# The first expert layer's opening: keys copied earlier, two GpSimd jobs placed inside the rounds, unread products, and gates that enter one unit later

## The diff under test

`WEIGH0` begins at unit 3 in place of unit 2, so the loops over units begin at 3 and three units are computed before the first gate product. ScalarE copies the keys before the statistics of the second normalisation. `keys_low` and `par_low` of the late parameters move on GpSimd from before the rounds to behind the splits of experts 2 and 3. Fourteen products that nobody reads stand before the transposes. VectorE takes `gate0(0)` one step earlier.

```diff
-WEIGH0 = {2: (0,), 3: (1,), 4: (2,), 5: (3,), 6: (4,), 7: (5,), 8: (6, 7), 9: (8,), 10: (9,), 11: (10,), 12: (11,),
-          13: (12,), 14: (13,)}
+FIRST_WEIGHED = 3
+WEIGH0 = {3: (0,), 4: (1,), 5: (2,), 6: (3, 4), 7: (5,), 8: (6, 7), 9: (8,), 10: (9,), 11: (10,), 12: (11,), 13: (12,),
+          14: (13,)}
...
             split0_down(1)
-            keys_low()
-            pool.wait_ge(par_hi_ready, 2)
-            par_low(NEARLY, NSPLIT)
-            pool.wait_ge(par_lo_ready, 2)
             for r in range(2, E0):
                 split0_up(r)
                 split0_down(r)
+                if r == 2:
+                    keys_low()
+                if r == 3:
+                    pool.wait_ge(par_hi_ready, 2)
+                    par_low(NEARLY, NSPLIT)
+                    pool.wait_ge(par_lo_ready, 2)
...
-            ln_std(2, 0, NT)
-            full_then_high(1, 1)
-
             for g in range(GROUPS):
                 act.wait_ge(k_psum, g // 2 * 2 + 2)
...
+            ln_std(2, 0, NT)
+            full_then_high(1, 1)
             act.preload_act_table(ACT.Silu)
...
+            gate0(0)
             step(dve.tensor_tensor(comb0[:, :, :], first0[:, :, :], second0[:, :, :], ALU.add))
-            gate0(0)
...
             dve.tensor_tensor(parts0[:, :, 2, :], rest, parts0[:, :, 1, :], ALU.subtract).then_inc(parts0_ready, 1)
+            gate0(1)
             dve.wait_ge(combT0_psum, 1)
             dve.tensor_copy(combT0[:, :], bank[6].bitcast(BF16)[0:3 * E0, :]).then_inc(combT0_ready, 1)
 
-            gate0(1)
-            for u in range(2, UNITS0 - 1):
+            gate0(2)
+            for u in range(FIRST_WEIGHED, UNITS0 - 1):
                 for i, v in enumerate(WEIGH0[u]):
...
+            for _ in range(14):
+                mm(bank[7], par_hi[:, 0:P], par_hi[:, 0:HALF], start=True, stop=True)
             transpose_rows(NT + B)
...
             a0(0)
             places()
             b0(1)
+            a0(1)
+            b0(2)
             turn_comb0()
-            a0(1)
-            for u in range(2, UNITS0):
+            a0(2)
+            for u in range(FIRST_WEIGHED, UNITS0):
                 for v in WEIGH0.get(u, (UNITS0 - 2, UNITS0 - 1)):
                     gates0(v)
                 b0(u)
```

## The program it belongs to

```python
x = x + _L0_xattn_ref(ctx_1024, _layernorm(x), conv_w, conv_b, 256, 256, 4)    # a strided convolution and shifted rows
x = x + _L0_ffn_ref(_layernorm(x), router_w, router_b, W, V, W_out)            # 8 experts, the best 2 of each row
x = x + _L1_xattn_ref(_layernorm(x), ctx_1024, ctx_1024, Wq, bq, Wk, bk, ...)  # 16 heads over 77 keys
x = x + _L1_ffn_ref(_layernorm(x), router_w, expert_bias, w_gate, w_down, ...) # 160 experts, the best 8

# inside _L0_ffn_ref
router_logits = x_flat @ router_w.T + router_b
top_vals, top_ids = jax.lax.top_k(router_logits, TOP_K)
top_probs = jax.nn.softmax(top_vals, axis=-1)
for e in range(N_EXPERTS):
    tok, slot = jnp.nonzero(top_ids == e, size=CAPACITY, fill_value=(N, 0))
    w = probs_pad[tok, slot][:, None]
    xin = x_pad[tok]
    a = xin @ W[e]
    b = xin @ V[e]
    y = a * (b * jax.nn.sigmoid(b)) @ W_out[e]
    out = out.at[tok].add(y * w)
```

## Baseline

| | |
|---|---|
| time, median of 3 (lowest to highest) | 432.86 us (430.48 to 433.47) |
| the profiled execution | 431.72 us |
| its span | 429.9 us |
| mean granted TensorE clock | 0.956 |
| TensorE busy | 385.9 us (90%) |
| VectorE busy | 356.7 us (83%) |
| ScalarE busy | 276.1 us (64%) |
| GpSimd busy | 131.9 us (31%) |

### Its profile

One profiled execution on the slowest core, in us unless ns is written; L12 is line 12 of the kernel. 1 busy time (PEld: TensorE's weight loads), 2 busy tenths in 40 slices (PEclk: granted clock), 3 DMA queues, 4 the chain that ended last, 5 costly groups with the idle time before them and its releaser, 6 DMA issues.

```text
span 429.9 us, 5329 instructions
## 1 busy us (share of the span) xinstructions
PE 385.9 (90%) x1694; PEld 284.1 (66%) x1694; DVE 356.7 (83%) x500; ACT 276.1 (64%) x422; POOL 131.9 (31%) x112
## 2 busy tenths in 40 slices
PE   0587999999587988899999999999999999999995
PEld 0475777776354433756877677777887788878883
DVE  3987887877876566775999999998899889989996
ACT  1460644654358573577777768877888787867762
POOL 3435055742004099223133213321332243210000
PEclk9958999999978699699999999999999999999999
DMA  6301111202000013117985599759995789951721
GB/s 189 134 0 37 39 39 38 74 17 100 0 0 2 0 49 101 49 40 161 211 214 134 136 228 219 173 146 204 221 212 147 159 216 226 208 123 55 178 63 50
DMA packets 25691, 49.34 MB, mean 115 GB/s; under 512 B 2223, under 2 KB 6343, under 8 KB 25663
## 3 DMA queue, kind: packets, MB, share of 16 engines
q1 hardware_dynamic: 24375, 47.46, 45.7%
q10 hardware_dynamic: 1288, 1.53, 1.2%
HBM read 47.97 MB, written 1.02 MB: 114 GB/s over the span
## 4 chain that ended last, share of the span: by engine, by line
PE 65%; DVE 18%; issue 6%; DMA 5%; ACT 3%; SPq 1%; ACTq 1%; DVEq 0%
PE psum L1242 19%; PE psum L1243 17%; PE psum L1244 17%; DMA raw<-w_in 3%; PE psum L1432 2%; PE psum L1463 2%; DVE values_room L1198 2%; DVE stats L861 1%; DVE nmax L1058 1%; SPq L450 1%; DVE xn L873 1%; DVE stacks L1202 1%; DVE hw L1198 1%; PE psum L1404 1%; PE psum L1339 1%
## 5 line engine op out<-in xcount | busy, mean ns | idle before, releaser
L1242 PE MATMUL psum<-xT_hi,w_hi 128*128 128x512 f32 x224 | 94.5, 422 | 3.0 <-ACT k L677 1.3
L1243 PE MATMUL psum<-xT_lo,w_hi 128*128 128x512 f32 x224 | 89.6, 400 | 0.0
L1244 PE MATMUL psum<-xT_hi,w_lo 128*128 128x512 f32 x224 | 89.3, 399 | 0.0
L1202 DVE TENSOR_TENSOR stacks<-hw,stacks 128x1024 fp32r<-128x1024 f32 x40 | 53.1, 1327 | 6.9 <-ACT stacks L805 6.4
L1242 PEld LDWEIGHTS psum<-xT_hi,w_hi 128*128 128x128 f32 x224 | 42.7, 191 | 22.5 <-issue 5.4
L805 ACT ACTIVATE stacks<-hw 128x1024 fp32r<-128x1024 f32 x40 | 42.2, 1056 | 12.5 <-DVE hw L1198 12.5
L1244 PEld LDWEIGHTS psum<-xT_hi,w_lo 128*128 128x128 f32 x224 | 42.8, 191 | 10.2
L1243 PEld LDWEIGHTS psum<-xT_lo,w_hi 128*128 128x128 f32 x224 | 42.9, 191 | 8.1 <-issue 0.2
L507 POOL TENSOR_TENSOR w_hi<-raw,const 128x512 fp32r<-128x512 f32 (+1 forms) x21 | 23.4, 1113 | 64.6 <-PE psum L1244 38.9
L543 POOL TENSOR_TENSOR h_all<-raw,h_all 128x512 fp32r<-128x512 f32 x12 | 20.9, 1742 | 68.7 <-ACT h_all L823 68.7
L540 POOL TENSOR_TENSOR w_lo<-raw,w_hi 128x512 fp32r<-128x512 f32 x15 | 25.9, 1725 | 51.4 <-ACT w_hi L814 51.4
(11 more groups left out here) (263 smaller groups left out, 839.9 us busy)
## 6 DMA issues: line engine op xcount, KB each, us to landing
raw<-w_in SPq DMA_DIRECT2D x20, 512.0 KB, 4.1
turned<-gate_dram SPq DMA_DIRECT2D x20, 512.0 KB, 7.1
more_room<-gate_dram SPq DMA_DIRECT2D x20, 512.0 KB, 7.7
gate<-gate_dram SPq DMA_DIRECT2D x20, 512.0 KB, 8.6
raw<-w_in SPq DMA_DIRECT2D x8, 384.0 KB, 3.1
resid<-x SPq DMA_DIRECT2D x1, 512.0 KB, 4.3
gate_dram<-gate_rows SPq DMA_DIRECT2D x1, 480.0 KB, 3.7
par<-split_in ACTq DMA_DIRECT2D x1, 464.0 KB, 8.4
```

Source lines behind the costliest of these rows:

```text
L1202: dve.tensor_tensor(h1_lo[w % NH1], weighed[w % NHW], h1_hi[w % NH1].bitcast(F32), ALU.subtract)\
L1242: mm(dst, wh, rh, start=start, stop=False)
L1243: mm(dst, wh, rl, start=False, stop=False)
L1244: return mm(dst, wl, rh, start=False, stop=stop)
```

## Expected

TensorE was taken to bound the first expert layer from 38 us on. Stalls of 4.8 and 4.9 plus 2.8 us half clock, less 7 gained in the opening, gave about 5 us slower: 438.0 us, range 434.0 to 441.5.

## Measured

The kernel now needs 2.2% more time.

| | before | after |
|---|---|---|
| time, median of 4 (lowest to highest) | 431.78 us (430.48 to 433.47) | 441.72 us (440.13 to 449.16) |
| ratio after to before, 95% interval | | 1.022 (1.017 to 1.028) |

The kernel became slower by about 2%, some 9.5 us. A later measurement of the same pair gave 1.029 (1.021 to 1.037).

What follows compares the result with a forecast made beforehand.

Steps and rivals of the forecast that it cites:

- the mechanism: Expert rounds: down products one unit later leave GpSimd's split chain uncovered, stalling TensorE; loss 12.5 us against 7 us gained.
- the half clock behind the pauses: Behind the stalls ahead of units 6 and 8: each brings about 1.4 us at half clock, 2.8 together.
- the gain of the opening: Opening of the first expert layer: earlier first product, filled pause before the gates' transposes, no half clock: 7 us gained.
- a discount for overlaps: On the whole sum: 5.5 us slower, less a little for overlaps, gives 5 us slower.
- The pauses: TensorE ahead of units 6 and 8: new stalls waiting for GpSimd's chain, 4.8 and 4.9 us.
- 0.8 us off for a GpSimd that runs faster: Stall ahead of unit 6: 5.6 us, about 4.8 if GpSimd runs faster beside an idle VectorE.

## Looking back

### Why the prediction was right, and where it was short

The kernel was forecast to become slower, 432.86 to 438.0 us in a range of 434.0 to 441.5, and it went from 431.78 to 441.72 us. The direction and the mechanism were right; the size came out at nearly twice the forecast, 9.9 us in place of 5.1, and the measured median lies 0.2 us above the range. Three terms were too favourable: the half clock behind the pauses, the gain of the opening, and a discount for overlaps.

Two executions of the changed kernel were profiled, one of 449.16 us (the first profile) and one of 442.66 us (the second). The changed stretch of the program, from the last step of the second normalisation to the down products of the last unit, took 88.4 us before and 97.1 and 96.7 us in them.

**The main cause.** The gates enter one unit later, so every early down product stands one unit later on TensorE, and the buffers of the down weights come free one unit later. GpSimd may split the next weights only then, and its chain of splits, which a whole unit of products used to cover, stands bare. TensorE waits 5.11 us ahead of unit 6 and 4.99 us ahead of unit 8, where the kernel before waited for nothing. With one line of the gate table changed, so that the down products of units 1 and 3 stood where they used to while three units still went ahead of the gates, the pauses were 1.60 and 2.53 us and the changed stretch took 91.6 us, 5.1 to 5.5 us less. What was left beyond the kernel before came with the two GpSimd jobs that had moved into the rounds.

**The pauses: right.** They were forecast as 4.8 and 4.9 us, from the length of GpSimd's chain in the kernel before (4.74 us), the length of the moved job, and the products left to cover it. They measured 5.11 and 4.99 us. The first forecast took 0.8 us off for a GpSimd that runs faster while VectorE is idle, and that is what the trace shows: the chain took 5.43 us where 4.74 and the job's 1.48 make 6.22. What was missing is that the two gate products, counted with 0.65 us, stood beside the chain for 0.38 us only. A chain that ends when its reader starts (58.88 and 58.93 us) has no slack, and what is put into it can be added up.

**The two moved jobs: a part only.** With the gates as before and the jobs left in the rounds, the pauses were 1.51 and 2.85 us and the time 1.007 of before (1.003 to 1.012). The stretch took 91.2 us, 3.2 more than with the jobs put back as well (88.0). With the jobs put back and the third unit kept, pauses of 4.33 and 3.02 us stayed and the stretch was 97.6 us long: the opening lost what the rounds gained, as three small steps of VectorE took 4.35 us beside GpSimd's work in place of 0.63. So the shifted down products account for more than the jobs do.

**The half clock behind the pauses: mis-sized.** The forecast took 1.4 us for each, 2.8 together, from the half clock behind one pause of 2.15 us in the opening. A unit takes 4.67 us in the kernel before. Behind the first pause it took 6.4 us in the first profile and 6.7 in the second, and behind the second pause 7.5 and 6.1. That is 1.7 + 2.9 us lost in the first profile and 2.0 + 1.4 in the second, so the term is 3.4 to 4.6 us and differs from execution to execution. That the pauses bring it was tested: with the second pause filled by twenty unread products the granted clock behind it was 1.00 in place of 0.77, and the rest of the stretch took 40.2 us, as before the change, in place of 41.7 and 42.8. The Trainium skill, in "TensorE: Matmul & The Clock Gate", section "Part 1: The HAM clock gate", says that the clock has two levels, that activity lifts it, and that the number of slow products at a cold start is "run-variable". These traces agree, with about 7 and 15 slow products behind the same pause.

**The opening's gain: over-sized.** The forecast was 7 us. The first product of unit 0 did come earlier, as forecast: 4.23 us behind the start of the stretch in the first profile (26.80 - 22.57) and 4.78 in the second, in place of 7.25. But the time up to the gates did not all go. In the first profile TensorE has two new pauses in place of the one of 2.15 us: 1.05 us until the choice of experts is known, and 1.19 us until VectorE's `gate0(0)` frees the bank. In the second it has none, but the twelve products of unit 0 ran at half clock. Counted up to where unit 6 could start, without the down product that before stood ahead of it, the gain is 37.23 - 31.62 = 5.6 us in the second profile and 6.1 us in the first. Of the first profile:

```profile
30.86 0.43 PE L1301 MATMUL psum<-chosen,const 128*128 128x64 f32 x2 [1.05 <-DVE chosen L977]
...
35.49 0.47 PE L1245 MATMUL psum<-xT_hi,w_hi 128*128 128x512 f32 x1 [1.19 <-DVE gated L944]
```

**The sum again, with what was measured.** Pauses (taken from where unit 6 and unit 8 could have started) 5.2 + 5.1, half clock 3.4, opening -5.6: 8.1 us, and the stretch is 8.4 us longer in the second profile. In the first it is 5.2 + 5.1 + 4.6 - 6.1 = 8.8 us for 8.7. The forecast had 4.8 + 4.9 + 2.8 - 7 = 5.5 and took another half microsecond off for overlaps that did not exist. The sums miss the measured stretch by 0.3 and 0.1 us. What the forecast lacked is therefore the clock (0.6 to 1.8), the opening (0.9 to 1.4), the pauses (0.6) and that discount (0.5).

**What stays open.** The stretch explains 8.4 to 8.7 us of the 9.9. The attention stage behind it, the same code, took 74.3 to 83.5 us in the profiles of this study, by its granted clock, and whether the change moves that clock or chance does is not settled. In the second measurement the kernel was 2.9% slower, but executions of equal mean granted clock differ as in the first. At 0.951 to 0.953 the kernel before took 429.8 to 434.8 us and the changed one 440.1 to 442.2; at 0.933 to 0.935 it was 435.8 to 439.7 and 445.8 to 449.2. That is some 9 us at either clock, about what the stretch gives.

### What to carry to other kernels

Before work is moved on a pipelined engine, look at what it gives back as well as at what it needs: here a later gate was free for VectorE and ScalarE, but the down product behind it was also what freed the weight buffer, and the helper's chain behind that had 0.05 us of slack ahead of unit 6. A gap on a helper engine is not free time when it ends with a wait for the critical engine: GpSimd's pause of 10.38 us in the kernel before lay ahead of the release, and the jobs were put behind it, where each microsecond counted in full. And price a new pause of TensorE with the half clock that follows it, as a range: here 1.4 to 2.9 us for one of five.

### What the runs showed that was not expected

A VectorE cast of 128x64 took 0.20 us alone and 1.95 us beside a GpSimd subtraction of 2.20 us, when the two GpSimd jobs stood ahead of the rounds. In the kernel before the same cast took 0.79 us, and it ended when that subtraction did; a product of 128x1024 with one input in PSUM kept its 1.22 us beside it. So a small step on a critical chain can be held for the length of a GpSimd job. Equal code ran at very different clocks: the attention stage, untouched, took from 74.3 to 83.5 us. And the fourteen unread products that should hold the clock did not hold it alike: over the opening (from the start of the stretch to about 20 us behind it) it was 1.00 in the first profile of the changed kernel, while the second has 0.86 over 25 us.

```profile
20.00:40.50 20.50, 18.07 (x97) 13.54 (x95) 17.04 (x54) 8.54 (x14) 7.33 (x8) 1.00 0.07 20
```

```profile
19.84:45.00 25.16, 25.16 (x115) 19.22 (x114) 20.63 (x45) 9.43 (x11) 7.33 (x8) 0.86 0.10 32
```
